# Biases loaded with stage one's constants, and stage two's first loads issued in stage one's last strip

## The edit

The two biases get SBUF tensors and a semaphore outside both stages, and are loaded right after stage one's constants. SyncE issues the loads of the first three groups of composites at the second set of the last strip, and those of the first two groups of h at its sixth and tenth set. The wait for all stores of stage one is split: composites, and h up to a channel. In stage two ScalarE issues the next load of h at the third channel of a group and that of composites at its fourth, and the output weights are loaded after the second group's stores.

```diff
+        b_in, b_dw = (sems.enter_context(nc.sbuf_tensor(name, [128, C], F32)) for name in ("b_in", "b_dw"))
+        b_loaded = sems.enter_context(nc.semaphore("b_loaded"))
+        def load_biases(sp):
+            for t, src in ((b_in, b_in_r), (b_dw, b_dw_r)):
+                sp.dma_start(t[:], src.to_broadcast([128, C])).then_inc(b_loaded, DMA)
...
-        def all_stored(eng):
+        def composites_stored(eng):
             for k in range(E_SLOTS):
                 eng.wait_ge(e_stored[k], DMA * len(range(k, 2 * PARTS * PAIRS, E_SLOTS)))
-            for done in piece_stored:
+        def h_stored_to(eng, c):
+            for k in range(2):
+                eng.wait_ge(h_stored[k], DMA * PIECES * len(range(k, STRIPS - 2, 2)))
+            for done in piece_stored[0:-(-c * PIECES // C)]:
                 eng.wait_ge(done, DMA)
...
             load(1)
+            load_biases(sp)
...
-                    if a == sets_total - 2:
+                    if u == STRIPS - 1 and m == 1:
                         sp.wait_ge(x_hi, CUTS * STRIPS)
                         sp.wait_ge(x_lo, CUTS * STRIPS)
+                        for k in range(E_SLOTS):
+                            sp.wait_ge(e_stored[k], DMA * len(range(k, 2 * PAIRS, E_SLOTS)))
+                        load_e, load_h = first_loads
+                        for k in range(3):
+                            load_e(sp, k)
+                    if u == STRIPS - 1 and m in (5, 9):
                         sp.wait_ge(mm_done, (STRIPS - 1) * SETS)
                         for k in range(2):
                             sp.wait_ge(h_stored[k], DMA * PIECES * len(range(k, STRIPS - 2, 2)))
                         sp.wait_ge(piece_stored[0], DMA)
-                        for k in range(E_SLOTS):
-                            sp.wait_ge(e_stored[k], DMA * len(range(k, 2 * PAIRS, E_SLOTS)))
-                        first_loads(sp)
+                        load_h(sp, (5, 9).index(m))
...
-            all_stored(sp)
...
-    FREE_EARLY, UP_TO_DIRECT = 640, 9088
+    FREE_EARLY, UP_TO_DIRECT = 640, 7040
...
-        def first_loads(sp):
-            load_h(sp, 0)
-            load_e(sp, 0)
-            for t, src in ((b_in, b_in_r), (b_dw, b_dw_r)):
-                sp.dma_start(t[:], src.to_broadcast([128, C])).then_inc(b_loaded, DMA)
-            load_e(sp, 1)
-            load_e(sp, 2)
-            load_h(sp, 1)
...
-            sp.dma_start(w[:], w_out_t.rearrange("(f p) d -> p f d", p=128)).then_inc(w_loaded, DMA)
-            sp.dma_start(bias[:], b_out_c).then_inc(w_loaded, DMA)
+            composites_stored, h_stored_to, tables_used, all_done = before
+            composites_stored(sp)
+            h_stored_to(sp, C)
             for k in range(GROUPS):
                 store_g(k)
+                if k == 1:
+                    sp.dma_start(w[:], w_out_t.rearrange("(f p) d -> p f d", p=128)).then_inc(w_loaded, DMA)
+                    sp.dma_start(bias[:], b_out_c).then_inc(w_loaded, DMA)
...
                 if k == 0:
                     all_done(act)
-                    all_stored(act)
                     load_h(act, 2)
             act.wait_ge(b_loaded, 2 * DMA)
             for c in range(C):
                 k, j = divmod(c, GRP)
+                if c == 0:
+                    composites_stored(act)
+                    load_e(act, E_SLOTS)
+                if j == 2 and k + H_SLOTS < GROUPS:
+                    if k == 0 or (k + H_SLOTS) % 8 == 0:
+                        h_stored_to(act, (k + H_SLOTS) // 8 * 8 * GRP + 8 * GRP)
+                    load_h(act, k + H_SLOTS)
+                if j == 3 and k + E_SLOTS + 1 < GROUPS:
+                    load_e(act, k + E_SLOTS + 1)
                 if k + AHEAD < GROUPS:
                     composite_hi(k + AHEAD, j % 2, 1 - j // 2)
                 if j == 0:
-                    if k + H_SLOTS < GROUPS:
-                        load_h(act, k + H_SLOTS)
-                    if k == 0:
-                        load_e(act, E_SLOTS)
-                    if k + E_SLOTS + 1 < GROUPS:
-                        load_e(act, k + E_SLOTS + 1)
-
                     wait(act, g_stored[k % 2], G_DMAS * DMA * (k // 2))
```

More of the change, by code:

```diff
@@ L67, in sem, with conv_in_beside_composites @@
         return self.sems.enter_context(self.nc.semaphore(f"{self.name}_{name}"))
-def conv_in_beside_composites(nc, sems, first_loads, x, w_in_t, filt_t, wdw_t, cos_c, tap_c, e_dram, h_dram, h_last):
+def conv_in_beside_composites(nc, sems, load_biases, first_loads, x, w_in_t, filt_t, wdw_t, cos_c, tap_c, e_dram, h_dram, h_last):
     D, H, W = x.shape
@@ L419, in on_vector, with composites_applied_then_conv_out @@
                     put_stage(dve, a, d, t, 1, dve.tensor_copy, by_dve)
-    return (on_sync, on_tensor, on_scalar, on_gpsimd, on_vector), (all_stored, tables_used, all_done)
-def composites_applied_then_conv_out(nc, sems, before, b_in_r, b_dw_r, e_dram, h_dram, h_last, w_out_t, b_out_c, g_dram, y):
+    return (on_sync, on_tensor, on_scalar, on_gpsimd, on_vector), (composites_stored, h_stored_to, tables_used, all_done)
+def composites_applied_then_conv_out(nc, sems, before, b_in, b_dw, b_loaded, e_dram, h_dram, h_last, w_out_t, b_out_c, g_dram, y):
     GROUPS, _, STORED, _, BX = h_dram.shape
@@ L492, in composites_applied_then_conv_out @@
         n.sbuf("up_to_xs", [128, FREE_EARLY // 4])
-        b_in, b_dw = n.sbuf("b_in", [128, C]), n.sbuf("b_dw", [128, C])
         eraw = n.sbuf("eraw", [128, E_SLOTS, SPREAD, GRP, SPREAD])
@@ L504, in composites_applied_then_conv_out @@
         ps = o.psum("ps", [128, BUFS, 2 * BANK])
-        b_loaded = n.sem("b_loaded")
         e_loaded = [n.sem(f"e_loaded{i}") for i in range(E_SLOTS)]
@@ L631, in on_tensor @@
             LOWER, UPPER = slice(0, 64), slice(64, 128)
-            all_stored, tables_used, all_done = before
+            composites_stored, h_stored_to, tables_used, all_done = before
             all_done(pe)
@@ L821, in on_vector @@
                     dve.tensor_scalar(dst, src, bias[:, 0:1], None, ALU.add).then_inc(y_out[1], 1)
-    return (on_sync, on_tensor, on_scalar, on_gpsimd, on_vector), first_loads
+    return (on_sync, on_tensor, on_scalar, on_gpsimd, on_vector), (load_e, load_h)
 def program(nc, x, w_in_t, b_in_r, filt_t, wdw_t, b_dw_r, w_out_t, b_out_c, cos_c, tap_c, y):
@@ L836, in program @@
         h_last = sems.enter_context(nc.sbuf_tensor("h_last", [128, C, BX], F32))
+        b_in, b_dw = (sems.enter_context(nc.sbuf_tensor(name, [128, C], F32)) for name in ("b_in", "b_dw"))
[3 more added lines that the diff above has]
+                sp.dma_start(t[:], src.to_broadcast([128, C])).then_inc(b_loaded, DMA)
         before = []
-        then, first_loads = composites_applied_then_conv_out(nc, sems, before, b_in_r, b_dw_r, e_dram, h_dram, h_last,
+        then, first_loads = composites_applied_then_conv_out(nc, sems, before, b_in, b_dw, b_loaded, e_dram, h_dram, h_last,
                                                              w_out_t, b_out_c, g_dram, y)
-        first, events = conv_in_beside_composites(nc, sems, first_loads, x, w_in_t, filt_t, wdw_t, cos_c, tap_c, e_dram, h_dram, h_last)
+        first, events = conv_in_beside_composites(nc, sems, load_biases, first_loads, x, w_in_t, filt_t, wdw_t, cos_c,
+                                                  tap_c, e_dram, h_dram, h_last)
         before += events
```

## The program it belongs to

```python
x = lax.conv_general_dilated(x, w_in, (1, 1), 'SAME', dimension_numbers=DN)
x = x + b_in[None, :, None, None]
xp = x.reshape(B, C, H // P, P, W // P, P).transpose(0, 1, 2, 4, 3, 5)   # P = 8
xf = jnp.fft.rfft2(xp)
xf = xf * fft_filter
xp = jnp.fft.irfft2(xf, s=(P, P))
x = xp.transpose(0, 1, 2, 4, 3, 5).reshape(B, C, H, W)
x = lax.conv_general_dilated(x, w_dw, (1, 1), 'SAME', dimension_numbers=DN, feature_group_count=C)
x = x + b_dw[None, :, None, None]
x = jax.nn.gelu(x, approximate=False)
x = lax.conv_general_dilated(x, w_out, (1, 1), 'SAME', dimension_numbers=DN)
return x + b_out[None, :, None, None]
```

## Where the time went without the edit

| | before |
|---|---|
| time, median of 3 runs | 1333.17 us (1327.76 to 1334.8) |
| profiled execution, its own time | 1338.09 us |
| its span on the slowest core | 1336.3 us (all cores 1320.6 to 1336.3) |
| TensorE (PE) busy | 1159.9 us, 87% |
| VectorE (DVE) busy | 928.8 us, 70% |
| ScalarE (ACT) busy | 738.3 us, 55% |
| moved by DMA | 320.24 MB, mean 240 GB/s |

### One profiled run, no edit

One profiled execution on the slowest core, in us unless ns is written; L12 is line 12 of the kernel. 1 busy time (PEld: TensorE's weight loads), 2 busy tenths in 40 slices (PEclk: granted clock), 3 DMA queues, 4 the chain that ended last, 5 costly groups with the idle time before them and its releaser, 6 DMA issues.

```text
span 1336.3 us, 31452 instructions; the slowest of 8 cores (1320.6 to 1336.3 us)
## 1 busy us (share of the span) xinstructions
PE 1159.9 (87%) x13072; PEld 1039.2 (78%) x13072; DVE 928.8 (70%) x1279; ACT 738.3 (55%) x1006; POOL 27.3 (2%) x77
## 2 busy tenths in 40 slices
PE   2988988899966999999999999999999787777776
PEld 2988988899856999999999999999998743333332
DVE  4757666576746777676666667676676489888887
ACT  2655555555634555455445445544554388777775
POOL 0000000000020000000000000000000000000000
PEclk9988998989987999999999999999999999999999
DMA  8499799899986788787777778777888499999993
GB/s 184 113 273 298 211 253 302 215 281 268 281 232 176 226 237 238 224 231 225 221 217 237 219 218 235 227 214 206 232 237 210 124 313 322 316 314 320 321 324 89
DMA packets 249332, 320.24 MB, mean 240 GB/s; under 512 B 15116, under 2 KB 195942, under 8 KB 242150
## 3 DMA queue, kind: packets, MB, share of 16 engines
q1 hardware_dynamic: 235382, 245.02, 64.3%
q10 hardware_dynamic: 13808, 73.20, 19.3%
HBM read 156.42 MB, written 153.09 MB: 232 GB/s over the span
## 4 chain that ended last, share of the span: by engine, by line
DMA 32%; PE 31%; DVE 12%; SPq 9%; issue 8%; ACT 7%; ACTq 0%; DVEq 0%
DMA gelu<-sp_g 19%; PE out_ps L625 13%; SPq L565 6%; DMA y<-h_last 5%; PE in_tp L291 5%; DMA hidden<-in_h_first 3%; PE out_ps L671 3%; DVE h_last L821 3%; PE in_psx L264 3%; DVE out_graw L818 3%; ACT sp_g L721 3%; PE in_psx L265 2%; ACT sp_ehi L689 2%; ACT out_ghi L738 1%; PE in_tp L284 1%
## 5 line engine op out<-in xcount | busy, mean ns | idle before, releaser
L625 PE MATMUL out_ps<-sp_hi,sp_ehi 64*128 64x272 f32 (+8 forms) x3072 | 468.8, 299 | 50.7 <-DVE sp_lo L808 50.1
L625 PE MATMUL out_ps<-sp_lo,sp_ehi 64*128 64x272 f32 (+9 forms) x3072 | 464.1, 295 | 0.0
L625 PE MATMUL out_ps<-sp_hi,sp_elo 64*128 64x272 f32 (+9 forms) x3072 | 463.0, 295 | 0.0
L721 ACT ACTIVATE sp_g<-out_ps,sp_b_dw 128x561 f32<-128x561 f32 x256 | 186.5, 730 | 320.3 <-DMA gelu<-sp_g 202.5
L625 PEld LDWEIGHTS out_ps<-sp_hi,sp_ehi 64*128 64x128 f32 (+1 forms) x3072 | 302.0, 180 | 57.3 <-DVE sp_lo L808 33.1
L625 PEld LDWEIGHTS out_ps<-sp_hi,sp_elo 64*128 64x128 f32 (+1 forms) x3072 | 303.1, 180 | 0.0
L625 PEld LDWEIGHTS out_ps<-sp_lo,sp_ehi 64*128 64x128 f32 (+1 forms) x3072 | 303.0, 180 | 0.0
L775 DVE TENSOR_TENSOR sp_elo<-sp_eraw,sp_ehi 64x448 fp32r<-64x448 f32 (+1 forms) x256 | 144.1, 564 | 122.5 <-ACT sp_ehi L689 117.9
L671 PE MATMUL out_ps<-out_ghi,out_w_parts 128*64 128x512 f32 x512 | 169.1, 412 | 62.6 <-DVE out_graw L818 50.1
L264 PE MATMUL in_psx<-in_w_hi,in_xsplit 128*128 128x256 f32 x512 | 144.2, 310 | 40.3 <-DVE in_xsplit L377 16.9
L671 PEld LDWEIGHTS out_ps<-out_ghi,out_w_parts 128*64 128x64 f32 x512 | 63.0, 139 | 143.1 <-DVE out_graw L818 94.1
(11 more groups left out here) (58 smaller groups left out, 1204.1 us busy)
## 6 DMA issues: line engine op xcount, KB each, us to landing
out_graw<-gelu SPq DMA_DIRECT2D x54, 1056.0 KB, 13.8
sp_h<-hidden ACTq DMA_DIRECT2D x41, 960.0 KB, 10.7
hidden<-in_h_first SPq DMA_DIRECT2D x64, 512.0 KB, 5.2
hidden<-h_last SPq DMA_DIRECT2D x56, 512.0 KB, 6.7
gelu<-sp_g SPq DMA_DIRECT2D x64, 363.0 KB
gelu<-sp_g SPq DMA_DIRECT2D x64, 330.0 KB
sp_h_third<-hidden ACTq DMA_DIRECT2D x21, 960.0 KB, 10.6
in_xs<-x SPq DMA_DIRECT2D x32, 512.0 KB, 8.5
```

The lines of the kernel that those rows point to most:

```text
L625: return pe.matmul(bank[0:rows * BLK_X, r0 + down - t0:r1 + down - t0, 0:cols], real(weights[:, at * BLK_X:(at + rows) * BLK_X]), real(v[p ...
L721: act.activation(g[:, k % 2, j], ps[:, c % BUFS, AT[c % 2]:AT[c % 2] + TY * TROW].rearrange("p (t c) -> p t c", c=TROW)[:, :, 0:TX], ACT.G ...
```

## Timing with the edit

The kernel now needs 0.63% less time.

| | before | changed |
|---|---|---|
| time, median | 1328.84 us (20 runs, 1321.8 to 1341.27) | 1321.62 us (20 runs, 1310.2 to 1345.9) |
| ratio to the kernel before, 95% interval | | 0.9937 [0.9913, 0.9962] |
| spans by core in the profiled execution | 1320.6 to 1336.3 us | 1304.8 to 1322.9 us |
| last eviction of stage one ends, mean of 8 cores | 384.9 us | 389.7 us |
| from there to the first stage-two matmul | 21.9 us | 8.3 us |

The kernel is faster by 0.63%; of 1328.84 us that is 8.4 us, and by the interval 5 to 12 us. The ratio compares only the runs in the chip's faster state (two of the changed kernel's twenty were in the slower one), so it is not the ratio of the two medians.

The account below looks back on a forecast made before the run. The prediction saw TensorE standing still between the stages, 17.0 of 23.2 us waiting for loads, and 26.2 us lost in stage two. 1333 - 12 (turn) - 4 (stage two) = 1317 us, 8 times in 10 between 1303 and 1329 us.

Parts of the forecast that it names:

- the turn between the stages: Last eviction of stage one to first stage-two matmul, 23.2 us: 17 us saved less 5 us given back, net 12 us.
- The wait for loads goes: Between the stages: the 17.0 us wait for stage-two loads goes; VectorE's preparation of 6.1 us stays.
- Stage one pays part of it back: In stage one's last strip: moved loads, about 2.5 MB, make composites land later, so stage one ends 5 us later.
- Four microseconds from stage two: In stage two: later load issues take away ScalarE's 55.9 us wait for VectorE; TensorE gains 4 of its 26.2 us.
- strongest fear: In stage two: later loads cost half a microsecond in 64 groups, 32 us: 1353 us; slower by over 0.5%: 0.09.

## Afterwards

### Why the prediction was partly right

**The main cause is the turn between the stages.** Asking for the biases, three groups of composites and two of h ahead of stage one's end cut the gap between stage one's last eviction and stage two's first matmul from 21.9 to 8.3 us (mean of the cores). That last eviction itself came 4.8 us later, so stage two began 8.8 us earlier. Seen from TensorE, which is done with stage one before that eviction, the wait between the stages fell from 22.7 to 14.4 us. The kernel became faster by 0.63%, 8.4 us. The change without the re-timing of stage two's load issues started stage two at 398.4 us, against 406.8 us before, and the mean over its cores' spans was 7.5 us below that of the kernel before; with the full change, run on another chip, it was 7.7 us below.

**The wait for loads goes: right, but too large.** The prediction took 17.0 us of waiting for loads out of the gap and left 6.1 us of VectorE's work. On average 13.6 us went and 8.3 us stayed. About 1.3 us of the difference come from the core that it read, the profiled slowest, with a gap of 23.2 us where the mean was 21.9. The larger part, about 2.2 us, is VectorE's work, which is longer than the prediction read. It left out what comes between the last eviction and VectorE's first split of h into a high and a low part, hidden behind the loads until then: on the changed kernel's slowest core VectorE first clears the borders of its tiles, and the split begins 1.23 us after the last eviction, at 391.89 us. From there to the first matmul it is 7.0 us, not 6.1, as the first split itself takes 1.43 us in place of 0.49.

**Stage one pays part of it back: right, and the size partly by luck.** The estimate was 5 us, with no sum behind it, from staging slots that wait for composite stores. Stage one ended 4.8 us later, and ScalarE's wait for these stores rose from 0.3 to 9.5 us; in a second profiled execution of the changed kernel it ended at 393.8 us, 8 to 9 us later than without the early loads, with a wait of 10.4 us. The DMA engines were already full in that stretch of the last strip (101.5% of their time on one queue, core 4), and a composite store there took 8.4 in place of 4.6 us to land (mean of the cores). It is not the order of one queue: with the two h loads issued by ScalarE the wait was 13.2 us and stage one ended at 392.9 us. With the two h loads put back behind the last strip's stores the wait fell to 4.9 us, but the first of them then took 13.33 us to land, the gap was 21.1 us, and the time was that of the kernel before (1.0006). So the loads cost stage one some microseconds wherever they come from, and are still worth it.

**Four microseconds from stage two: wrong.** This is the step that failed. The prediction held that issuing h and composites at the third and fourth channel of a group would take away ScalarE's wait for VectorE at the first, and so give TensorE 4 of its 26.2 idle us. The wait went (51.6 us to none, mean of the cores), but TensorE's idle time behind VectorE did not follow: 24.6 us against 23.1 before, and over all profiled executions 20.4 us in the five with the re-timing against 21.0 us in the three without. With the re-timing alone in the kernel before the time did not move: 1.0000 [0.9972, 1.0029], an interval that leaves room for a gain of 3.7 us at most, and the mean over the cores' spans was 0.1 us lower. ScalarE, once it is past that wait, stands still for TensorE instead (36.2 us before, 140.8 us after, mean of the cores). Why TensorE waits for VectorE in stage two stays open. The prediction's strongest fear, later loads that cost half a microsecond in each of 64 groups, did not come true either: the same run shows no loss.

**The bias was not the cause by itself.** The chain of waits in the kernel before named a bias load (11.72 us), but the prediction treated the loads as one late batch, and rightly. With the biases alone moved the gap fell from 21.9 to 18.4 us only, and the change of the time stayed within its interval, 0.9985 [0.9947, 1.0023].

The predicted 1317 us lie 4.6 us below the measured 1321.62. It started from 1333 us, the median of three runs, where twenty runs gave 1328.84: 16 us of gain were forecast, 8.4 came. Of the missing 7.6 us, 4 are stage two's, and 12 - 8.8 = 3.2 us the turn's; the rest is within the noise. That 1317 us came so near is in part luck: the start, 4.2 us too high, made up for about half of the gain that did not come.

### What to carry to other kernels

When several late loads end at nearly the same time, the one that the chain names is only the last: moving it alone uncovers the next, and here two loads of the batch left late kept nearly the whole wait (21.1 of 21.9 us). Loads that are brought forward into a stretch where the DMA engines are full delay what is stored there, so look for the stage's staging slots and count their wait in; another issuing engine did not help here. Measure what was gained on the engine that stands still: the gap behind the last eviction shrank by 13.6 us, TensorE's wait by 8.3 us. A wait taken away from an engine that then waits for something else was worth nothing to the path here.

### What the runs showed of the hardware

VectorE's first split of stage two (sp_hi, 128 x 512) takes 1.42 to 1.43 us on every core where it comes right behind stage one, and 0.49 us in the kernel before and in the kernel with late h loads. What differs is GpSimd's clearing (MEMSET) of the composites' low part beside it. The timelines of the changed kernel's core 2 (start us, us, what), VectorE and then GpSimd:

```profile
391.89 1.43 DVE L804 TENSOR_SCALAR sp_hi<-sp_h,b_in 128x512 fp32r<-128x512 f32 x1
```

```profile
391.35 1.69 POOL L749 MEMSET sp_elo<- 64x1920 f32 x1
393.09 1.54 POOL L750 MEMSET sp_elo<- 64x1536 f32 x1
```

The split spans the end of the first clearing at 393.04 us and ends 0.3 us behind it. GpSimd's second clearing, in which the split ends, takes 1.54 us here and 1.37 us in the kernel before. That the two hold each other up fits these times, and 0.9 us of the 8.3 us left in the gap would be due to it; it was not tried alone. The Trainium skill, page "SBUF — State Buffer", section "Who interferes with whom", has an exclusive lock on a port pair that VectorE and GpSimd share: when VectorE's instruction runs in a mode that uses two ports, as `tensor_scalar` can, the later of the two waits for the whole of the earlier. The trace agrees in direction and not quite in size: waiting for the clearing's end (1.15 us) and then taking 0.49 us would make 1.64 us, where 1.43 us were measured. That the lock is the cause, no run here shows.
